# A transformer block on one core: transposes of one height, paired first maxima, and a reordered start of the expert part

## The chip, the cores and the metric

The kernel runs on one core of one Trainium2 chip. The metric is the device time of one execution in microseconds (us). The kernel before takes 390.46 us, the median of three runs (389.77 to 391.75).

## The reference

The block computes, on an input of 4 sequences of 512 tokens with 256 features in fp32:

```
xn  = layernorm(x)
qkv = xn @ Wqkv.T + b          # 16 heads of 16
att = softmax(q k / 4) v;      a = att @ out_w.T + out_b
gate = xn @ gate_w.T;          top-1 of 8 experts, capacity 320
h   = gelu(xn[slots] @ wi[e]); y = h @ wo[e]        # 256 -> 1024 -> 256
x + a + probs * y[slot of the token]
```

A token's slot in its expert is its rank among the tokens that chose this expert; 8 experts with 320 slots each make 2560 slots.

## The kernel before, in words

Each engine has its own instruction stream, written out by hand, and the streams meet in semaphores. There is no planner; the order of work is the order of the code. PE is TensorE, DVE VectorE, ACT ScalarE, POOL GpSimd, SP the queue from which most transfers are issued. Nearly every matrix product is made from three: each operand is split in a high and a low part (`_h`, `_l`), and high*high, low*high and high*low are added (`product`, lines 1090 to 1092). Splits cost an ACT copy (high) and a DVE or POOL subtraction (low).

The order on PE is as follows.

- **Start.** Weights and tokens are transposed (`turn`, line 1085, a product with the identity). Values with gate logits and 16 tiles of queries and keys (`queries_keys(n)`) are computed. ACT and DVE split each such tile into a ring of 8 places (`parts`), and SP stores it, 512 KB each, to DRAM (`parts_scratch`, line 382). DVE computes the slot of each token in two halves (`slots`, ending in `to_slot`, line 924). POOL writes zeros over all 2560 slots in DRAM (line 451, 2560 KB), waits for them, and scatters the 2048 token rows there with 16 indirect transfers (line 465).
- **Experts.** Expert 0's 320 rows are loaded from DRAM (`load_rows`, lines 342 and 344: two tiles of 128 rows and one of 64) and transposed (`turn_rows`, 6 transposes, into two PSUM banks). The transposed rows are split (`rows_high`, `rows_low`). Then 48 products (`up`, 16 for each of three terms) give the hidden layer in four steps of two banks, banks 0 and 1 or banks 6 and 7; ACT takes gelu twice and DVE subtracts. Then the next expert's rows are turned, and 48 products (`down`) give the output, which ACT copies to `yT` and PE turns back during the next expert's up part (`turn_back`). `keep_warm(n, bank)` runs n small products that nobody reads, to keep PE busy over a wait.
- **Weights of the experts** come in 4 pieces of 512 KB (`load_piece(k, e)`, from SP), each split by ACT (`split_high`) and by DVE (pieces 0 and 1) or POOL (2 and 3, line 455) (`split_low`). The products of a piece wait for its low part (`w_lo[k]`).
- **First maxima.** The attention needs each query's maximal score. Those of the first two of 16 head groups, 16 steps, are computed among the down products of experts 2 to 7 (`first_max`, table `FIRST_MAX`: after which down step i of which expert). A step is two matmuls of 48 rows and 512 columns (line 1236) in PSUM banks 4 and 5, which DVE reduces (line 976, 1.2 us). All 16 steps use this pair of banks, so each waits for the reduction of the one before (`s_red`).
- **Attention.** 16 groups, each with scores, exponentials, weighted values and projections, PE, ACT, DVE and POOL side by side. POOL loads the split queries and keys back from DRAM (`load_stack`, line 493) ahead of it. The first loads stand in POOL's stream inside the expert part.

What sets the order around the change: SP issues in the order of its code. In the kernel before, its piece loads of expert 0 stand ahead of the 16 stores, the stores from the ninth on wait until expert 0's rows have arrived (`n == RING`), and expert 1's pieces 0 and 1 follow the store n = 12, pieces 2 and 3 the last one. `hidden` shares memory with `parts`, so gelu's high output of expert 0 waits for stores. POOL's stream is: zeros, scatter, rows of experts 0 and 1, low parts of pieces 2 and 3, `load_stack(0, (0,))`, the split of the output weights, and then one low part after the other with the rest of the stack loads between them.

Of the kernel before, what the change touches and what calls it, by code (L numbers as in the profile page):

```python
# [17 lines left out]
F32 = mybir.dt.float32  # L18
# [6 lines left out]
P = 128  # L25
# [16 lines left out]
def transformer_block(nc, x_in, wqkv_in, bqkv_in, wo_in, bo_in, gate_in, wi_in, wout_in, out):  # L42
# [45 lines left out]
    with ctx:  # L88
# [147 lines left out]
        s_index = sem("s_index")  # L236
        d_scatter = sem("d_scatter")
        s_bvb, s_bvp, s_bias, s_xb = sem("s_bvb"), sem("s_bvp"), sem("s_bias"), sem("s_xb")
# [4 lines left out]
        w_lo = [sem(f"w_lo{k}") for k in range(4)]  # L243
        s_yhalf = sem("s_yhalf")
        d_xd, s_xdT, s_xdh, s_xdl = [sem(f"d_xd{n}") for n in range(4)], sem("s_xdT"), sem("s_xdh"), sem("s_xdl")
        s_h, s_gelu, s_gh, s_gl = sem("s_h"), sem("s_gelu"), sem("s_gh"), sem("s_gl")
# [74 lines left out]

        FIRST_MAX = {2: (2, 4, 7), 3: (2, 4, 7), 4: (2, 4, 7), 5: (2, 4, 7), 6: (4, 7), 7: (1, 4)}
        FIRST_OF = {e: sum(len(FIRST_MAX[i]) for i in FIRST_MAX if i < e) for e in range(E + 1)}
        assert FIRST_OF[E] == 16

# [11 lines left out]
        def load_rows(eng, e):  # L337

            rows = xd[e % 2]
            if after(e, 1):  # L340
                eng.wait_ge(s_xdT, e - 1)
            eng.dma_start(rows[:, 0:2, :], xd_d[bass.ds(e * CAP, 2 * P), :].rearrange("(t p) d -> p t d", p=P)
                          ).then_inc(rows_sem(e), 16)
            eng.dma_start(rows[0:CAP - 2 * P, 2, :], xd_d[bass.ds(e * CAP + 2 * P, CAP - 2 * P), :]
                          ).then_inc(rows_sem(e), 16)
# [6 lines left out]
        def _(sp):  # L352
# [19 lines left out]

            sp.wait_ge(d_x[B - 1], 16)
            for k in range(4):
                load_piece(k, 0)
            for n in range(N_QK):
                b, m = divmod(n, QK_TILES)
                sp.wait_ge(s_lo, n + 1)
                if n == RING:
                    sp.wait_ge(rows_sem(0), 32)  # L380
                dst = parts_d[b, m // KT].rearrange("c (m p) s -> p c m s", p=P)[:, :, m % KT, :]
                sp.dma_start(dst, parts[:, n % RING, :, :].bitcast(F32)).then_inc(d_parts[n % RING], 16)
                if n == RING + HALF:
                    load_piece(0, 1)
                    load_piece(1, 1)
# [43 lines left out]
        def _(pool):  # L429
# [16 lines left out]
            pool.iota(m_i[:], [[1, NT * E]], base=0, channel_multiplier=-1).then_inc(s_const, 1)  # L446
            pool.iota(dump_i[:], [[P, NT]], base=SLOTS, channel_multiplier=1).then_inc(s_const, 1)
            pool.wait_ge(s_pool, 4)
            pool.wait_ge(d_x[B - 1], 16)
            per = SLOTS // P  # L450
# [102 lines left out]
            for n in range(4):  # L553
                pool.wait_ge(d_parts[n], 16)
            load_stack(0, (0,))
            split_output_weights()
            pool.memset(vslot[:], 0.0).then_inc(s_vz, 1)
            for e in range(1, E - 1):
                expert(e)
                if e == 1:  # L560
                    load_stack(0, (1,))
                    load_ones(0)
                if e in (3, 4):
                    load_stack(1, (e - 3,))
                if e == 2:
# [75 lines left out]
        def _(act):  # L641
# [74 lines left out]
            act.wait_ge(s_wTh, 6)  # L716

            def rows_high(e):
                act.wait_ge(s_xdT, e + 1)
                if after(e, 0):  # L720
# [7 lines left out]
            rows_high(0)  # L728

# [88 lines left out]
        def _(dve):  # L818
# [107 lines left out]
            def split_low(k, e):  # L926
                dve.wait_ge(w_hi[k], e + 1)
                dve.tensor_tensor(piece(k, wi_l, wo_l), piece(k, raw_wi, raw_wo), piece(k, wi_h, wo_h).bitcast(F32),  # L928
                                  ALU.subtract).then_inc(w_lo[k], 1)

            def rows_low(e):
                dve.wait_ge(s_xdh, e + 1)
                dve.tensor_tensor(xdT_l[:], ps[:, row_bank(e):row_bank(e) + 2, 0:CAP], xdT_h[:].bitcast(F32), ALU.subtract
                                  ).then_inc(s_xdl, 1)
# [29 lines left out]
            rows_low(0)  # L964
            dve.wait_ge(s_bvp, 1)
# [4 lines left out]
            def reduce_max(g, c):  # L970

                dve.wait_ge(s_smax, 8 * g + c + 1)
                if c == 0 and g > 1:
                    dve.wait_ge(s_msplit, g - 1)
                slot = 2 * (place_of_max(g, c) % 3) if g > 1 else 4
                dve.tensor_reduce(negm[:, g % 2, c:HG * TB:8], ps[:, slot:slot + 2, :], AX_X, ALU.max,  # L976
# [97 lines left out]
        def _(pe):  # L1074
# [117 lines left out]
            def project_bias():  # L1192
# [6 lines left out]
                last.then_inc(s_bvp, 1)  # L1199

            def turn_rows(e):
                pe.wait_ge(rows_sem(e), 32 * max(e // 2, 1))
                if e == 1:
                    pe.wait_ge(s_lo, N_QK)
# [17 lines left out]
            keep_warm(24, 3)  # L1222
            turn_rows(0)
            keep_warm(30, 3)

# [5 lines left out]

            def row_maxima(g, c, slot):

                pr, t = divmod(c, TB)
                for half in range(2):
                    last = pe.matmul(ps[:, 2 * slot + half, :], head_pair(g, pr, half, False, MAX_ROW)[:, t * P:(t + 1) * P],  # L1236
                                     head_pair(g, pr, half, True, MAX_ROW), start=True, stop=True)
                last.then_inc(s_smax, 1)

            def first_max(n, e):  # L1240

                if n == 0:
                    pe.wait_ge(d_stack[0], 16 * STACK_LOADS)
                if n > 0:
                    pe.wait_ge(s_red, n)
                if e < E - 1:
                    pe.wait_ge(s_xdl, e + 2)
                else:
                    pe.wait_ge(s_mev, 1)
                row_maxima(*divmod(n, 8), 2)  # L1250

            def turn_back(e):
                pe.wait_ge(s_yT, e + 1)
                if e < E - 1:
                    pe.wait_ge(s_xdl, e + 2)
                    if FIRST_OF[e + 1]:
# [7 lines left out]
            def expert(e):  # L1264
# [3 lines left out]
                for i in range(FT):  # L1268
                    n = HALF * e + i // 2
                    if i % HALF == 0:  # L1270
                        pe.wait_ge(w_lo[i // HALF], e + 1)
                    if i == 0:
                        pe.wait_ge(s_xdl, e + 1)
# [20 lines left out]
                for i in range(FT):  # L1294
# [12 lines left out]
                    if i in max_at:  # L1307
                        first_max(FIRST_OF[e] + max_at.index(i), e)

# [18 lines left out]
            def max_scores(g, c):  # L1328
# [4 lines left out]
                free_slot(at)  # L1333
                row_maxima(g, c, at % 3)

# [124 lines left out]
```

## Time and profile before

| | |
|---|---|
| median of three runs | 390.46 us |
| the profiled execution's own time | 390.28 us |
| its span in the trace | 388.5 us |
| time around the span | 1.78 us |
| granted TensorE clock, mean | 0.988 |
| PE busy | 365.9 us, 94% |
| DVE, ACT, POOL busy | 72%, 65%, 53% |

The trace is of one execution. A row names the engine, the line, what is written and read, and how many instructions were merged (x6). Times are from the start of the span. A matmul's duration contains its latency, and the next one starts before it ends; what an instruction costs PE is seen from the distance of the starts, not from the duration. Text in brackets is the idle time of the engine before the instruction and what ended it.

### The profile page before, as it was taken

To read this page: it belongs to the slowest core of one execution; us is meant where nothing else is said; L and a number is where in the kernel's file an instruction comes from. 1 tells how busy PE (TensorE), PEld (TensorE's weight loads), DVE (VectorE), ACT (ScalarE), POOL (GpSimd) and SP (SyncE) were. 2 spreads that over 40 slices of the span, in tenths; PEclk is the share of its full clock that TensorE was granted. 3 is DMA by queue.
4 is the path that set the end of the run, shared out by engine and by line. 5 is a ranking of instruction groups with operands and counts; after the bars stand their busy time and mean duration, and the time that the engine had idled before them with its cause. 6 is when DMAs were issued, how large, how long until landed. Compare 5 with 4: busy or idle time off the path is not lost.

```text
span 388.5 us, 6732 instructions
## 1 busy us (share of the span) xinstructions
PE 365.9 (94%) x2551; PEld 242.1 (62%) x2551; DVE 278.9 (72%) x368; ACT 251.8 (65%) x333; POOL 204.9 (53%) x284
## 2 busy tenths in 40 slices
PE   7999989999999999999989999999899999999973
PEld 7888869999988989899963334333333433433332
DVE  3996663467847585656658998989899898998213
ACT  1656744494746455474846777787678778787960
POOL 2105773099232726322253476894978858878330
PEclk9999999999999999999999999999999999999995
DMA  6696969986836666522135242161704317020011
GB/s 231 189 358 246 317 200 321 380 285 202 245 136 193 195 193 199 204 72 72 36 81 126 57 114 53 45 140 39 198 23 118 100 45 179 2 59 2 8 49 55
DMA packets 35564, 56.03 MB, mean 144 GB/s; under 512 B 3966, under 2 KB 22412, under 8 KB 35532
## 3 DMA queue, kind: packets, MB, share of 16 engines
q1 hardware_dynamic: 26960, 34.22, 26.9%
q0 software_dynamic: 7344, 20.20, 19.1%
q10 hardware_dynamic: 1228, 1.19, 0.9%
q8 instruction: 20, 0.33, 0.3%
q14 instruction: 12, 0.10, 0.1%
HBM read 37.37 MB, written 17.83 MB: 142 GB/s over the span
## 4 chain that ended last, share of the span: by engine, by line
PE 50%; DMA 15%; issue 9%; POOL 8%; ACT 7%; DVE 7%; SPq 3%; ACTq 0%; DVEq 0%; POOLq 0%
PE ps L1360 10%; PE ps L1090 8%; PE ps L1342 8%; PE ps L1236 8%; PE ps L1092 7%; PE ps L1091 7%; DMA stack<-mrow 7%; ACT probs L792 6%; DMA slots_scratch<-zeros 4%; POOL slots_scratch L465 4%; SPq L412 3%; DVE wi_l L928 2%; POOL wo_l L455 2%; DMA b_rows<-in_L_attn_Wqkv_b 2%; PE ps L1085 2%
## 5 line engine op out<-in xcount | busy, mean ns | idle before, releaser
L976 DVE TENSOR_REDUCE negm<-ps 128x2 f32<-128x1024 f32 x128 | 151.0, 1216 | 28.8 <-PE ps L1236 28.7
L792 ACT ACTIVATE probs<-ps 128x1024 f32<-128x1024 f32 x128 | 126.0, 1025 | 36.7 <-PE ps L1342 35.1
L455 POOL TENSOR_TENSOR wo_l<-raw_wo,wo_h 128x1024 fp32r<-128x1024 f32 x16 | 38.6, 2417 | 76.2 <-ACT wo_h L682 76.2
L1360 PE MATMUL ps<-probs,vslot 128*32 128x512 f32 (+1 forms) x640 | 71.4, 519 | 0.1
L1342 PE MATMUL ps<-stack 50*128 50x512 f32 x256 | 59.3, 463 | 5.2 <-DMA stack<-mrow 4.4
L1236 PE MATMUL ps<-stack 48*128 48x512 f32 x256 | 59.7, 463 | 2.9 <-DVE negm L976 2.4
L1002 DVE TENSOR_TENSOR hidden<-g,hidden 128x640 fp32r<-128x640 f32 x32 | 32.2, 1005 | 38.0 <-ACT hidden L748 38.0
L1342 PEld LDWEIGHTS ps<-stack 50*128 50x128 f32 x256 | 23.8, 183 | 50.8 <-DVE negm L976 17.4
L493 POOL DMA_DIRECT2D stack<-parts_scratch x96 | 48.9, 524 | 1.3 <-PE ps L1092 1.3
L1236 PEld LDWEIGHTS ps<-stack 48*128 48x128 f32 x256 | 24.0, 184 | 31.1 <-ACT probs L792 14.3
L1090 PE MATMUL ps<-hidden,wo_h 128*128 128x320 f32 x128 | 41.6, 325 | 0.6 <-POOL wo_l L455 0.6
L1090 PE MATMUL ps<-xdT_h,wi_h 128*128 128x320 f32 x128 | 40.8, 319 | 0.0
L1092 PE MATMUL ps<-xdT_l,wi_h 128*128 128x320 f32 x128 | 39.6, 309 | 0.0
L1091 PE MATMUL ps<-xdT_h,wi_l 128*128 128x320 f32 x128 | 39.5, 309 | 0.0
L1092 PE MATMUL ps<-hidden,wo_h 128*128 128x320 f32 x128 | 39.5, 309 | 0.0
L1091 PE MATMUL ps<-hidden,wo_l 128*128 128x320 f32 x128 | 39.5, 309 | 0.0
L742 ACT ACTIVATE g<-ps 128x640 f32<-128x640 f32 x32 | 22.6, 706 | 21.3 <-PE ps L1092 21.3
L1360 PEld LDWEIGHTS ps<-probs,vslot 128*32 128x32 f32 x640 | 12.7, 108 | 24.7 <-issue 22.6
L599 POOL TENSOR_TENSOR acc<-prj,acc 128x512 f32<-128x512 f32 x14 | 17.9, 1280 | 18.3 <-ACT prj L783 17.5
L1090 PEld LDWEIGHTS ps<-hidden,wo_h 128*128 128x128 f32 x128 | 24.0, 187 | 4.1 <-issue 2.7
L465 POOL DMA_INDIRECT slots_scratch<-xn,to_slot x16 | 15.6, 974 | 19.3 <-DMA slots_scratch<-zeros 14.7
L682 ACT ACTIVATE wo_h<-raw_wo 128x1024 fp32r<-128x1024 f32 x16 | 17.0, 1060 | 13.3 <-PE ps L1092 7.4
(155 smaller groups left out, 635.5 us busy)
## 6 DMA issues: line engine op xcount, KB each, us to landing
stack<-parts_scratch POOLq DMA_DIRECT2D x96, 128.0 KB, 3.4
raw_wi<-in_L_ffn_wi SPq DMA_DIRECT2D x16, 512.0 KB, 5.4
raw_wo<-in_L_ffn_wo SPq DMA_DIRECT2D x16, 512.0 KB, 5.1
parts_scratch<-parts SPq DMA_DIRECT2D x16, 512.0 KB, 5.0
slots_scratch<-zeros POOLq DMA_DIRECT2D x1, 2560.0 KB, 15.9
acc<-in_L_attn_hidden_states SPq DMA_DIRECT2D x4, 512.0 KB, 5.5
expert_rows_scratch<-y_rows SPq DMA_DIRECT2D x8, 256.0 KB, 2.1
out<-acc SPq DMA_DIRECT2D x3, 512.0 KB, 3.6
```

What stands on the lines that cost most here:

```text
L455: pool.tensor_tensor(piece(k, wi_l, wo_l), piece(k, raw_wi, raw_wo), piece(k, wi_h, wo_h).bitcast(F32), ALU.subtract).then_inc(w_lo[k], 1)
L465: pool.indirect_dma_start(out=xd_d, out_offset=bass.IndirectOffsetOnAxis(ap=to_slot[:, t:t + 1], axis=0), in_=xn[:, t, :], in_offset=None) ...
L493: pool.dma_start(dst.bitcast(F32), src[half]).then_inc(d_stack[p % 4], 16)
L792: act.activation(probs[:, st, HP * pr:HP * pr + HP, :], ps[:, 2 * slot:2 * slot + 2, :], ACT.Exp, scale=SCALE).then_inc(s_exp, 1)
L976: dve.tensor_reduce(negm[:, g % 2, c:HG * TB:8], ps[:, slot:slot + 2, :], AX_X, ALU.max, negate=True).then_inc(s_red, 1)
L1002: dve.tensor_tensor(hidden[:, tiles, LOW, :], g32[:, j % 2, :, :], hidden[:, tiles, HIGH, :].bitcast(F32), ALU.subtract).then_inc(s_gl, 1)
L1090: pe.matmul(dst, wh, xh, start=first, stop=False)
L1091: pe.matmul(dst, wl, xh, start=False, stop=False)
L1092: return pe.matmul(dst, wh, xl, start=False, stop=last)
L1236: last = pe.matmul(ps[:, 2 * slot + half, :], head_pair(g, pr, half, False, MAX_ROW)[:, t * P:(t + 1) * P], head_pair(g, pr, half, True, M ...
L1342: last = pe.matmul(ps[:, 2 * (at % 3) + half, :], head_pair(g, pr, half, True, ROWS)[:, st * P:(st + 1) * P], head_pair(g, pr, half, False ...
L1360: last = pe.matmul(ps[32 * j:32 * j + 32, 6, col], vslot[:, u, st, j, :], probs[:, st, HP * pr + side, col], start=(st == 0), stop=(st == ...
```

## The change

- All six transposes of an expert's rows take 128 rows: the third tile's lower half is padding (memsets of the unused half on POOL, semaphore `s_pad`), of which nothing is read later.
- Expert 0's rows are turned and split in two halves (`turn_first_rows`, `first_rows_high`, `first_rows_low`, one feature half each), and its first products wait for one half at a time. The warming products behind the turn are 6 instead of 30.
- The first maxima run two steps in a row, the second in banks 6 and 7 (which the hidden layer uses in its up part), in experts 3 to 7 instead of 2 to 7; each step waits for the reduction of the one two back. The up part waits, before its third step, for the reductions of the experts before.
- SP loads expert 0's weight pieces after the zeros have landed. It issues the load of expert 0's rows itself, after the scatter, ahead of the store n = 10; the stores n = 8 and 9 no longer wait for those rows.
- POOL's first stack loads come one expert later.

```diff
-        FIRST_MAX = {2: (2, 4, 7), 3: (2, 4, 7), 4: (2, 4, 7), 5: (2, 4, 7), 6: (4, 7), 7: (1, 4)}
-        FIRST_OF = {e: sum(len(FIRST_MAX[i]) for i in FIRST_MAX if i < e) for e in range(E + 1)}
+        FIRST_MAX = {3: (3, 6), 4: (3, 6), 5: (3, 6), 6: (4,), 7: (4,)}
+        FIRST_OF = {e: sum(2 * len(FIRST_MAX[i]) for i in FIRST_MAX if i < e) for e in range(E + 1)}
+        FIRST_BANKS = (4, 6)
...
@@ load_rows
-            if after(e, 1):
-                eng.wait_ge(s_xdT, e - 1)
+            if e == 2:
+                eng.wait_ge(s_xdT0, KT)
+            elif after(e, 2):
+                eng.wait_ge(s_xdT, e - 2)
...
@@ SP
-            sp.wait_ge(d_x[B - 1], 16)
+            sp.wait_ge(d_zero, 16)
             for k in range(4):
                 load_piece(k, 0)
             for n in range(N_QK):
                 b, m = divmod(n, QK_TILES)
                 sp.wait_ge(s_lo, n + 1)
-                if n == RING:
+                if n == RING + 2:
+                    sp.wait_ge(d_scatter, 16 * NT)
+                    load_rows(sp, 0)
                     sp.wait_ge(rows_sem(0), 32)
...
@@ POOL
+            pool.wait_ge(s_const, 3 + 2 * E + 2)
             pool.wait_ge(s_pool, 4)
+            pool.memset(xd_even[CAP - 2 * P:P, 2, :], 0.0).then_inc(s_pad, 1)
+            pool.wait_ge(s_pad, 1)
             pool.wait_ge(d_x[B - 1], 16)
...
             pool.wait_ge(d_scatter, 16 * NT)
-            load_rows(pool, 0)
             pool.wait_ge(s_qk, N_QK)
             load_rows(pool, 1)
+            pool.memset(xd_odd[CAP - 2 * P:P, 2, :], 0.0).then_inc(s_pad, 1)
+            pool.wait_ge(s_pad, 2)
...
-            load_stack(0, (0,))
             split_output_weights()
...
-                if e == 1:
-                    load_stack(0, (1,))
+                if e in (1, 2):
+                    load_stack(0, (e - 1,))
+                if e == 2:
                     load_ones(0)
-                if e in (3, 4):
-                    load_stack(1, (e - 3,))
+                if e in (4, 5):
+                    load_stack(1, (e - 4,))
...
@@ ACT
+            def first_rows_high():
+                for kt in range(KT):
+                    act.wait_ge(s_xdT0, kt + 1)
+                    act.activation(xdT_h[:, kt, :], ps[:, row_bank(0) + kt, 0:CAP], ACT.Copy).then_inc(s_xdh0, 1)
...
@@ DVE
+            def first_rows_low():
+                for kt in range(KT):
+                    dve.wait_ge(s_xdh0, kt + 1)
+                    dve.tensor_tensor(xdT_l[:, kt, :], ps[:, row_bank(0) + kt, 0:CAP], xdT_h[:, kt, :].bitcast(F32), ALU.subtract
+                                      ).then_inc(s_xdl0, 1)
...
@@ PE
+            def turn_first_rows():
+                pe.wait_ge(s_pad, 1)
+                pe.wait_ge(rows_sem(0), 32)
+                for kt in range(KT):
+                    for r, (at, _) in enumerate(ROW_TILES):
+                        last = turn(ps[:, row_bank(0) + kt, at:at + P], xd[0][:, r, kt * P:(kt + 1) * P], ident[:])
+                    last.then_inc(s_xdT0, 1)
...
-                    for r, (at, rows) in enumerate(ROW_TILES):
-                        last = turn(ps[:, row_bank(e) + kt, at:at + rows], xd[e % 2][0:rows, r, kt * P:(kt + 1) * P], ident[0:rows, 0:rows])
+                    for r, (at, _) in enumerate(ROW_TILES):
+                        last = turn(ps[:, row_bank(e) + kt, at:at + P], xd[e % 2][:, r, kt * P:(kt + 1) * P], ident[:])
...
             keep_warm(24, 3)
-            turn_rows(0)
-            keep_warm(30, 3)
+            turn_first_rows()
+            keep_warm(6, 3)
...
@@ first_max
-                if n > 0:
-                    pe.wait_ge(s_red, n)
-                if e < E - 1:
-                    pe.wait_ge(s_xdl, e + 2)
+                if n > 1:
+                    pe.wait_ge(s_red, n - 1)
+                if n % 2:
+                    pe.wait_ge(s_gelu, HALF * e + HALF)
+                    pe.wait_ge(s_gh, HALF * e + HALF)
+                elif e < E - 1:
+                    pe.wait_ge(s_xdl, e + 1)
                 else:
                     pe.wait_ge(s_mev, 1)
-                row_maxima(*divmod(n, 8), 2)
+                row_maxima(*divmod(n, 8), FIRST_BANKS[n % 2])
...
@@ expert, the up part
+                    if i == 2 and FIRST_OF[e]:
+                        pe.wait_ge(s_red, FIRST_OF[e])
                     for kt in range(KT):
+                        if i == 0 and e == 0:
+                            pe.wait_ge(s_xdl0, kt + 1)
...
                     if i in max_at:
-                        first_max(FIRST_OF[e] + max_at.index(i), e)
+                        for n in range(2):
+                            first_max(FIRST_OF[e] + 2 * max_at.index(i) + n, e)
```

## Rows read from the trace of the kernel before

**Rows 1.** Stretches: length, busy time (instructions) by engine, clock, DMA share, GB/s.
```profile
114.00:132.00 18.00, 17.75 (x115) 15.88 (x114) 11.58 (x12) 10.27 (x15) 7.80 (x8) 1.00 0.62 187
```

**Rows 2.** Timeline of PE, expert 3: start, duration, engine, line, tiles, count, idle before.
```profile
113.90 0.81 PE L1085 MATMUL ps<-ident,yT 128*128 128x128 f32 x6
118.96 1.16 PE L1085 MATMUL ps<-ident,xd_even 128*128 128x128 f32 x6
120.29 0.30 PE L1091 MATMUL ps<-hidden,wo_l 128*128 128x320 f32 x1
125.58 0.50 PE L1236 MATMUL ps<-stack 48*128 48x512 f32 x2 [0.25 <-DVE negm L976]
132.02 0.82 PE L1085 MATMUL ps<-ident,yT 128*128 128x128 f32 x6
```

**Rows 3.** Timeline of PE, the start: eight transposes of 128 rows and what follows.
```profile
22.55 1.03 PE L1085 MATMUL ps<-ident,xn 128*128 128x128 f32 x8
23.34 0.48 PE L1090 MATMUL ps<-xT_h,wT_h 128*128 128x512 f32 x1
```

**Rows 4.** Chain of waits, in expert 7: start, time until the next piece, what.
```profile
192.39 0.15 PE ps L1092
192.54 0.43 PE ps L1236
192.97 0.35 PE ps L1090
```

**Rows 5.** Timeline of PE in the attention: pairs of matmuls back to back.
```profile
205.41 0.50 PE L1236 MATMUL ps<-stack 48*128 48x512 f32 x2
205.75 0.39 PE L1342 MATMUL ps<-stack 50*128 50x512 f32 x2
205.98 0.39 PE L1236 MATMUL ps<-stack 48*128 48x512 f32 x2
```

**Rows 6.** Chain of waits, expert 4, around the first reduction.
```profile
140.24 2.27 DVE wi_l L928 x2
142.51 1.15 DVE negm L976
```

**Rows 7.** Timeline of PE, expert 1.
```profile
89.50 0.41 PE L1090 MATMUL ps<-hidden,wo_h 128*128 128x320 f32 x1 [0.62 <-POOL wo_l L455]
```

**Rows 8.** Timeline of POOL, expert 1.
```profile
80.53 3.10 POOL L493 DMA_DIRECT2D stack<-parts_scratch  x6
```

**Rows 9.** Timeline of all engines, from the zeros to expert 0.
```profile
15.85 1.48 POOL L451 DMA_DIRECT2D slots_scratch<-zeros  x1 [12.21 <-DMA acc<-in_L_attn_hidden_states]
27.92 0.39 ACT L686 ACTIVATE vg<-ps 128x264 f32<-128x264 f32 x1
30.02 0.17 DVE L924 TENSOR_TENSOR to_slot<-c_d,dump 128x8 int32<-128x8 f32 x1
32.08 1.05 POOL L465 DMA_INDIRECT slots_scratch<-xn,to_slot  x1 [14.74 <-DMA slots_scratch<-zeros]
54.31 0.78 POOL L342 DMA_DIRECT2D xd_even<-slots_scratch  x1 [2.07 <-DMA slots_scratch<-xn,to_slot]
54.76 1.51 PE L1080 MATMUL ps<-onesb 128*128 128x128 bf16 x24
57.66 1.22 PE L1085 MATMUL ps<-ident,xd_even 128*128 128x128 f32 x6 [1.38 <-DMA xd_even<-slots_scratch]
60.62 0.39 PE L1090 MATMUL ps<-xdT_h,wi_h 128*128 128x320 f32 x1
```

**Rows 10.** DMA queues from 20 to 21 us: packets, MB, share of 16 engines.
```profile
q1 hardware_dynamic: 109, 0.15, 85.8%
```

**Rows 11.** The same from 23 to 24 us.
```profile
q0 software_dynamic: 79, 0.32, 80.1%
q1 hardware_dynamic: 79, 0.08, 22.6%
```

**Rows 12.** The same from 44 to 48 us.
```profile
q1 hardware_dynamic: 603, 1.17, 82.0%
```

More of the change, by code:

```diff
@@ L236, in transformer_block @@
         s_index = sem("s_index")
-        d_scatter = sem("d_scatter")
+        d_scatter, s_pad = sem("d_scatter"), sem("s_pad")
         s_bvb, s_bvp, s_bias, s_xb = sem("s_bvb"), sem("s_bvp"), sem("s_bias"), sem("s_xb")
@@ L244, in transformer_block @@
         s_yhalf = sem("s_yhalf")
+        s_xdT0, s_xdh0, s_xdl0 = sem("s_xdT0"), sem("s_xdh0"), sem("s_xdl0")
         d_xd, s_xdT, s_xdh, s_xdl = [sem(f"d_xd{n}") for n in range(4)], sem("s_xdT"), sem("s_xdh"), sem("s_xdl")
@@ L716, in _ @@
             act.wait_ge(s_wTh, 6)
+            def first_rows_high():
+                for kt in range(KT):
+                    act.wait_ge(s_xdT0, kt + 1)
+                    act.activation(xdT_h[:, kt, :], ps[:, row_bank(0) + kt, 0:CAP], ACT.Copy).then_inc(s_xdh0, 1)
             def rows_high(e):
-                act.wait_ge(s_xdT, e + 1)
+                act.wait_ge(s_xdT, e)
                 if after(e, 0):
@@ L727, in _ @@
                     split_high(RAW_AT.index(n), 0)
-            rows_high(0)
+            first_rows_high()
             def turn_max(g):
@@ L929, in split_low @@
                                   ALU.subtract).then_inc(w_lo[k], 1)
+            def first_rows_low():
[3 more added lines that the diff above has]
+                                      ).then_inc(s_xdl0, 1)
             def rows_low(e):
-                dve.wait_ge(s_xdh, e + 1)
+                dve.wait_ge(s_xdh, e)
                 dve.tensor_tensor(xdT_l[:], ps[:, row_bank(e):row_bank(e) + 2, 0:CAP], xdT_h[:].bitcast(F32), ALU.subtract
@@ L963, in _ @@
                     split_low(LOW_AT.index(n), 0)
-            rows_low(0)
+            first_rows_low()
             dve.wait_ge(s_bvp, 1)
@@ L974, in reduce_max @@
                     dve.wait_ge(s_msplit, g - 1)
-                slot = 2 * (place_of_max(g, c) % 3) if g > 1 else 4
+                slot = 2 * (place_of_max(g, c) % 3) if g > 1 else FIRST_BANKS[c % 2]
                 dve.tensor_reduce(negm[:, g % 2, c:HG * TB:8], ps[:, slot:slot + 2, :], AX_X, ALU.max,
@@ L1203, in turn_rows @@
                 if e == 1:
+                    pe.wait_ge(s_pad, 2)
                     pe.wait_ge(s_lo, N_QK)
@@ L1230, in turn_max, with row_maxima @@
                      ).then_inc(s_mT, 1)
-            def row_maxima(g, c, slot):
+            def row_maxima(g, c, bank):
                 pr, t = divmod(c, TB)
                 for half in range(2):
-                    last = pe.matmul(ps[:, 2 * slot + half, :], head_pair(g, pr, half, False, MAX_ROW)[:, t * P:(t + 1) * P],
+                    last = pe.matmul(ps[:, bank + half, :], head_pair(g, pr, half, False, MAX_ROW)[:, t * P:(t + 1) * P],
                                      head_pair(g, pr, half, True, MAX_ROW), start=True, stop=True)
@@ L1254, in turn_back @@
                 if e < E - 1:
-                    pe.wait_ge(s_xdl, e + 2)
+                    pe.wait_ge(s_xdl, e + 1)
                     if FIRST_OF[e + 1]:
@@ L1271, in expert @@
                         pe.wait_ge(w_lo[i // HALF], e + 1)
-                    if i == 0:
-                        pe.wait_ge(s_xdl, e + 1)
+                    if i == 0 and after(e, 0):
+                        pe.wait_ge(s_xdl, e)
                     if i == 2 and e == 0:
@@ L1333, in max_scores @@
                 free_slot(at)
-                row_maxima(g, c, at % 3)
+                row_maxima(g, c, 2 * (at % 3))
             def scores(g, k):
```

## The prediction

> **What bounds the kernel now.** I read first the stretches: in the expert part PE is busy 17.75 of 18 us at full clock, while no other engine passes two thirds [rows 1]. So a microsecond taken from PE's own stream is a microsecond gained, as long as no producer comes late. Then PE's timeline, for its period and its gaps: from one turn-back to the next 18.12 us pass (132.02 - 113.90) [rows 2], and the reader should look at the distances of starts around the two odd kinds of work, the transposes and the maxima. Then the chain of waits, which runs on PE but takes a loop over DVE once per expert: split of two weight pieces, a reduction, and the second maximum behind it [rows 6]. Last the start, where PE is through with its queries at 54.76 and expert 0 begins at 60.62 only, with warming products, an idle 1.38 us until the rows land, and a serial turn, copy and subtraction between [rows 9]. The attention, from about 199 us on, is untouched, and I take its length as constant. All sums are made in the profiled execution: 388.5 us of span and 1.78 around it, 390.28, which is 0.18 under the median of 390.46.
>
> **Transposes of one height.** Six transposes, two of them of 64 rows, take from 118.96 to the second product of the down part at 120.29, which is 1.33 us, less one product slot of 0.15: 1.18 us [rows 2, 4]. Eight of 128 rows take 0.79 us to the next start, 0.099 each [rows 3], so six take 0.59, and 0.09 more for the slower first product behind any change of kind: 0.68. Gain 0.50 us per expert, for the seven turns of experts 1 to 7 3.5 us. The bounds: 0 if the extra time is not from the height but from something all six share, and 0.5. I take 0.5, since both rows are fp32 transposes with the same identity, and only the height differs. 
>
> **Maxima in pairs.** One step now costs 0.43 + 0.35 less a product's 0.15 = 0.63 us [rows 4]. A second pair of matmuls straight behind the first follows after 0.34, and a third after 0.23 [rows 5]; I add 0.24 us for the second step, so a double step costs 0.87. The wait adds 0.31 us to the middle step of each of experts 2 to 5 (the idle 0.25 with the issue gap before it) [rows 2]. Before: 16 x 0.63 + 4 x 0.31 = 11.3 us. After: 8 x 0.87 = 7.0. Gain 4.35 us, between 2.5 (second step at 0.34, and half of the waits back) and 4.6.
> The new waits, worked out in expert 3, where the split ends at 124.39 (142.51 less the period) [rows 6]: the down part starts about 119.6, step i=3 is through at 123.2, the double runs to 124.1, and i=6 is through at 126.7. The two reductions of 1.15 us end at 125.5 and 126.7. The next double's first step needs the first, its second step (127.05) the second: both are there, the latter with 0.2 us to spare. Its own reductions end about 129.7, and the next up part's third step, which now waits for them, comes at 130.2. The gelu that frees banks 6 and 7 ended before the down part began to use them. So I charge nothing, but the cover is thin. Padding memsets on POOL lie in its 12.21 us idle wait before the zeros [rows 9] and behind the load of expert 1's rows, where the low parts that follow are wanted only in expert 0's down part, over 7 us later.
>
> **Stack loads later.** In expert 1 the products of piece 3 wait 0.62 us for POOL [rows 7], with restart about 0.9, and POOL has spent 3.10 us on the stack loads just before [rows 8]. They move behind that split. Experts 0 and 1 also see their weights earlier, as below. I take 1.0 us; bounds 0 and 1.2. In expert 2 POOL has its loads to issue (3.1 + 1.2 us) before the low part for expert 3's piece 3, which is due some 7 us later; the first maximum now comes a whole expert later, so the stack is there.
>
> **The start.** The scatter started at 32.08 because the zeros landed then; its indices were there at 30.19 [rows 9]. With the weights out of the way the zeros, now 15.9 us beside 2.1 MB, will land before 30.2, so the scatter starts at 30.25, 1.8 us earlier; its second half's indices come just in time for that. It ended at 54.3 [rows 9], so now at 52.5 with an idle queue beside it, and about 1 us later with a busy one. Busy it is: the weights (2.1 MB) now run from about 26 on, and ten stores instead of eight (5.2 MB) go ahead of the rows, all in the SP queue. At the 0.29 MB/us of a full stretch [rows 12] 7.3 MB take 25.2 us, until 51.2, and with some 2.5 us in which no store is ready, as an estimate, until 53.7. So rows issued at 53.5 land about 56, the 24 warming products end at 56.27, and I put the turn at 56.7 instead of 57.66; bounds 56.27 and 58.5.
> From turn to first product it was 2.96 us [rows 9]. Now: three transposes and their latency 0.5, ACT's half 0.44 (264 columns take 0.39 [rows 9]), DVE's half 0.45, three handovers 0.2: 1.6 us. The second half is done 0.45 later, beside the first three products. The 6 warming products end within it. So expert 0 begins at 58.3, 2.3 us earlier (bounds 0.5 and 2.75). Behind it: stores 10 to 15 and expert 1's weights have 1.05 MB less ahead of them than before, about 3 us, while they are wanted 2.8 us sooner, so they stay level.
> Where I was in doubt is when the zeros start to move. They were issued at 15.85, yet from 20 to 21 only the SP queue's packets are seen [rows 10]; from 23 on the queues alternate packet by packet, 79 to 79 [rows 11]. The Trainium skill (DMA: Bandwidth & Descriptors, Queues, rings and completion order) says that an engine takes turns between the queues it has work for. By that rule the zeros had no work ready until 22, weights or not, would again land near 29, and the weights would push the stores back, which is the rival below; if they had been held by the weights, they land near 25.
>
> **Sum.** 2.3 (start) + 3.5 (seven turns) + 4.35 (maxima) + 1.0 (expert 1) = 11.15, so a span of 377.35, an own time of 379.1, and with the 0.18 by which the median lay above it 379.3. Between the two I predict 379.2.
>
> **Rivals.**
> 1. The weights collide. If the zeros land at 29.3, the same 25.2 us end at 54.5, or 57 with the stretches in which no store is ready; PE's queries from the eighth on may also wait for their ring places. The turn comes at 58 to 58.5, and 1.5 us of the start's gain is gone: 380.7. For it: rows 10 and 11. Against: the load that POOL issued at 54.31 had landed whole by 57.66 [rows 9], so POOL's queue by itself starts within 3 us.
> 2. DVE is late. With 0.2 us of margin a slower split or POOL's work beside it makes the second double or the next up part wait 0.5 us, in three experts twice: 3 us back, 382.2. For it: the margins above. Against: the 1.15 us reductions are constant.
> 3. The turn doesn't get cheaper: the gaps were not from the height. 3.5 us less gain, 382.7. Against: rows 3.
> 4. Slower. The same queue, but the zeros land as now (32.0) and the queue carries only 0.19 MB/us beside the scatter: 7.3 MB then last until 70.4, PE stands for its ring places and then for the rows, expert 0 starts at about 72, 11.4 later than now, against 8.85 gained elsewhere: 392.9. It decides from 0.20 MB/us down. Against: rows 12 show 0.29 in a stretch as full as that.
>
> **Chances.** Forecast 0.65, rival 1 0.17, rival 2 0.08, rival 3 0.06, rival 4 0.02, and 0.02 for anything that eats the gain to within 0.5% (1.95 us, about what a measurement of this kernel can tell from no change). The range: 377.5 at the low side (turn at 56.27, double step at 0.80, expert 1 at 1.2), and at the high side 382.3, which takes in rivals 1 and 2 and leaves half of rival 3 out. Faster 0.95, same 0.02, slower 0.03.
>
> **What would show it.** The period of experts 3 to 5 falls from 18.12 to 17.15, experts 1 and 2 to about 15.5; six transposes to the second product take 0.83 instead of 1.33; no idle before the maxima; the first product of expert 0 at 58.3; the scatter starts at 30.3. Wrong if the distances at the turn stay, if PE idles before a double or before the third up step, if the rows land after 57.5, or if the attention (PE's end of expert 7 to the end) is longer than before by over 0.5 us.

## The result and the profile after

The changed kernel takes 386.39 us, the median of five runs (385.48 to 388.45), against 390.59 (389.77 to 391.76) of the kernel before on the same chip: a ratio of 0.987, interval 0.983 to 0.991. I had predicted 379.2 in a range of 377.5 to 382.3. It is faster, by 4.2 us instead of 11. Its profiled execution has a span of 386.7 and an own time of 388.45, the slowest of the five.

The page of the changed kernel: the span, the line of busy times, and the granted clock in 40 slices; below it the clock line of the kernel before. The last slice is low in both. The 6 in the seventh slice and the one in the 34th have no counterpart before.

```profile
span 386.7 us, 6692 instructions
PE 360.8 (93%) x2527; PEld 242.2 (63%) x2527; DVE 274.9 (71%) x369; ACT 252.6 (65%) x334; POOL 203.9 (53%) x284
PEclk9999996999999999999999999999999996999996
```

```profile
PEclk9999999999999999999999999999999999999995
```

The expert part came out as summed. PE's timeline in expert 3, to be laid beside [rows 2]: the transposes to the second product take 118.85 - 118.05 = 0.80 us (predicted 0.83), a double step from its start to the product behind it 0.67, no idle stands before any of them, and the period is 130.10 - 112.99 = 17.11 (predicted 17.15, before 18.12).

```profile
112.99 0.82 PE L1106 MATMUL ps<-ident,yT 128*128 128x128 f32 x6
118.05 0.82 PE L1106 MATMUL ps<-ident,xd_even 128*128 128x128 f32 x6
118.85 0.31 PE L1112 MATMUL ps<-hidden,wo_l 128*128 128x320 f32 x1
122.32 0.73 PE L1266 MATMUL ps<-stack 48*128 48x512 f32 x4
122.99 0.41 PE L1111 MATMUL ps<-hidden,wo_h 128*128 128x320 f32 x1
125.82 0.73 PE L1266 MATMUL ps<-stack 48*128 48x512 f32 x4
130.10 0.82 PE L1106 MATMUL ps<-ident,yT 128*128 128x128 f32 x6
```

The start did not come out. The timeline of all engines, beside [rows 9]:

```profile
15.63 1.67 POOL L460 DMA_DIRECT2D slots_scratch<-zeros  x1 [11.62 <-DMA acc<-in_L_attn_hidden_states]
30.50 0.17 DVE L939 TENSOR_TENSOR to_slot<-c_d,dump 128x8 int32<-128x8 f32 x1
31.53 1.05 POOL L474 DMA_INDIRECT slots_scratch<-xn,to_slot  x1 [14.24 <-DVE to_slot L939]
50.78 0.97 POOL L474 DMA_INDIRECT slots_scratch<-xn,to_slot  x1 [0.31 <-issue]
55.25 1.51 PE L1101 MATMUL ps<-onesb 128*128 128x128 bf16 x24
57.02 0.36 SPq L346 DMA_DIRECT2D xd_even<-slots_scratch  x1
57.23 0.78 POOL L346 DMA_DIRECT2D xd_odd<-slots_scratch  x1 [5.47 <-DMA slots_scratch<-xn,to_slot]
61.37 1.51 PE L1106 MATMUL ps<-ident,xd_even 128*128 128x128 f32 x6 [4.60 <-DMA xd_even<-slots_scratch]
63.38 0.60 PE L1111 MATMUL ps<-xdT_h,wi_h 128*128 128x320 f32 x1
63.78 0.47 PE L1112 MATMUL ps<-xdT_h,wi_l 128*128 128x320 f32 x1
```

The last of the 16 scatters is issued at 50.78, half a microsecond before the one of the kernel before (51.27), and yet the rows are asked for at 57.02 instead of 54.31, because the scatter lands about 57. They arrive at 61.3: the load of two tiles (256 KB) lands 2.5 us after its issue, the one of the third tile (64 KB, issued at 57.42) only after 3.8 us. POOL's load of expert 1's rows starts at 57.23, between the two, since the same late scatter releases it. PE stands idle for 4.60 us, and then its products come 0.27 us apart instead of 0.15. The stretches of 2 us say why (columns as in [rows 1], the clock behind the five busy times): 0.50 is 1.2 GHz, and it was granted from 60 to 66.

```profile
58.00:60.00 2.00, 0.00 (x0) 0.00 (x0) 0.00 (x0) 0.00 (x0) 1.92 (x4) 0.90 0.93 285
60.00:62.00 2.00, 0.64 (x3) 0.67 (x4) 0.00 (x0) 0.00 (x0) 2.00 (x2) 0.50 0.12 43
64.00:66.00 2.00, 2.00 (x9) 2.00 (x9) 0.21 (x1) 0.00 (x0) 0.00 (x0) 0.50 1.06 363
```

Where the microseconds went, by the starts of the same instructions in the two traces (after less before): first product of expert 0 +2.8, turn-back of expert 0 +3.4, of expert 1 +1.8, of expert 2 -0.9, of expert 6 -4.9, first score of the attention -5.3, end -1.8. So from the turn-back of expert 0 to the attention 8.75 us were gained, the start lost 3.4, and the attention gave back 3.5 in this execution.

### The profile page after: what moved, and what is told of

It reads as the page before. It is cut to its first block, busy times and chain, and to the rows that moved or that the text cites. A ratio compares the mean times of both kernels' runs of the same rounds, so it can differ in the third digit from the quotient of the medians.

```text
span 386.7 us, 6692 instructions
## 1 busy us (share of the span) xinstructions
PE 360.8 (93%) x2527; PEld 242.2 (63%) x2527; DVE 274.9 (71%) x369; ACT 252.6 (65%) x334; POOL 203.9 (53%) x284
## 4 chain that ended last, share of the span: by engine, by line
PE 76%; ACT 6%; DMA 6%; DVE 5%; SPq 2%; issue 2%; POOL 0%; POOLq 0%; ACTq 0%
PE ps L1111 14%; PE ps L1113 13%; PE ps L1112 13%; PE ps L1398 11%; PE ps L1380 8%; PE ps L1266 8%; ACT probs L807 5%; PE ps L1106 5%; DMA stack<-mrow 5%; DVE negm L997 3%; PE ps L1101 3%; SPq L418 2%; DMA xd_even<-slots_scratch 1%; DVE parts L959 0%; DVE xT_l L887 0%
## 5 line engine op out<-in xcount | busy, mean ns | idle before, releaser
L1398 PE MATMUL ps<-probs,vslot 128*32 128x512 f32 (+1 forms) x640 | 72.8, 528 | 0.1
L1380 PE MATMUL ps<-stack 50*128 50x512 f32 x256 | 60.1, 469 | 6.0 <-DMA stack<-mrow 4.6
L1266 PE MATMUL ps<-stack 48*128 48x512 f32 x256 | 58.4, 462 | 1.9 <-DVE negm L997 1.4
L609 POOL TENSOR_TENSOR acc<-prj,acc 128x512 f32<-128x512 f32 x14 | 17.9, 1280 | 20.8 <-ACT prj L798 20.2
L1111 PEld LDWEIGHTS ps<-xdT_h,wi_h 128*128 128x128 f32 x128 | 24.6, 192 | 0.1
## 6 DMA issues: line engine op xcount, KB each, us to landing
slots_scratch<-zeros POOLq DMA_DIRECT2D x1, 2560.0 KB, 10.3
```

What stands on the lines that cost most here:

```text
L1111: pe.matmul(dst, wh, xh, start=first, stop=False)
L1266: last = pe.matmul(ps[:, bank + half, :], head_pair(g, pr, half, False, MAX_ROW)[:, t * P:(t + 1) * P], head_pair(g, pr, half, True, MAX_R ...
L1380: last = pe.matmul(ps[:, 2 * (at % 3) + half, :], head_pair(g, pr, half, True, ROWS)[:, st * P:(st + 1) * P], head_pair(g, pr, half, False ...
L1398: last = pe.matmul(ps[32 * j:32 * j + 32, 6, col], vslot[:, u, st, j, :], probs[:, st, HP * pr + side, col], start=(st == 0), stop=(st == ...
```

## The experiments

My theory after the comparison (A): the stores n = 8 and 9, set free by the change, share the 16 DMA engines with the last scatters, which then land late, and the rows, the idle time and the clock follow. Rivals: the weights behind the zeros fill the queue (B), or the rows are slow because SP's queue carries them (C).

**e1_hold8.** 

> The changed kernel, but the stores from n = 8 on (instead of 10) wait for the scatter and for expert 0's rows. Theory A (the stores 8 and 9, in flight beside the last scatters, delay the scatter's landing to 56.9 us and so the rows to 61.4): the scatter lands about 54, the rows about 57, PE idles under 1 us before the turn, the clock doesn't fall in expert 0, and the time is 381 to 382.5. Rival B (the weights moved behind the zeros push the queue): the rows still land after 60 and the time stays at 386.

```diff
-                if n == RING + 2:
+                if n == RING:
```

383.12 us, ratio 0.979 (0.971 to 0.986); the profiled execution has a span of 379.6. SP asks for the rows at 54.30, PE turns them at 57.26 after 0.71 idle, and the clock stays. The first product follows at 58.92, 1.66 us later (predicted 1.6). One thing was new, in the last row: PE waits in expert 1 for `yT`, since ACT stood 4.15 us for an output piece of expert 1's weights ahead of it.

```profile
54.30 0.36 SPq L346 DMA_DIRECT2D xd_even<-slots_scratch  x1
57.26 0.85 PE L1106 MATMUL ps<-ident,xd_even 128*128 128x128 f32 x6 [0.71 <-DMA xd_even<-slots_scratch]
58.92 0.39 PE L1111 MATMUL ps<-xdT_h,wi_h 128*128 128x320 f32 x1 [0.48 <-DVE xdT_l L949]
76.27 1.06 ACT L692 ACTIVATE wo_h<-raw_wo 128x1024 fp32r<-128x1024 f32 x1 [4.15 <-DMA raw_wo<-in_L_ffn_wo]
77.98 0.88 PE L1106 MATMUL ps<-ident,yT 128*128 128x128 f32 x6 [1.02 <-ACT yT L783]
```

Theory A holds: with the two stores held, the scatter lands 2.7 us earlier, and the rest follows. The queues from 51 to 52 us show the sharing: in the changed kernel SP's queue is full and the scatter's (q0) gets a tenth in this microsecond (in the three that follow 36.4%, 19.1% and 40.6%),

```profile
q1 hardware_dynamic: 152, 0.31, 85.5%
q0 software_dynamic: 23, 0.03, 10.6%
```

and in e1_hold8 the scatter has the engines to itself:

```profile
q0 software_dynamic: 104, 0.29, 86.4%
q1 hardware_dynamic: 12, 0.02, 6.3%
```

The last two scatters each land 6.2 us after their issue in the changed kernel, 3.9 and 3.6 us in e1_hold8, 3.5 and 2.8 in the kernel before. The rows gain too: here POOL asks for expert 1's rows 1.45 us behind SP's request, and the third tile of expert 0 lands 2.4 us after its issue instead of 3.8.

**e2_weights_first.** 

> The changed kernel, but expert 0's weight pieces are loaded after the tokens, beside the zeros, as in the kernel before. Theory A: the scatter starts some 0.5 us later, the stores 8 and 9 still run beside its end, PE still idles about 4 to 5 us, the clock falls, and the time stays within 1 us of 386.4. Rival B: the queue is free earlier, the rows land before 58, the time is 382 or less.

```diff
-            sp.wait_ge(d_zero, 16)
+            sp.wait_ge(d_x[B - 1], 16)
```

384.80 us, ratio 0.984 (0.975 to 0.993). PE idles 4.86 us, the turn is at 60.90, the clock falls. B is out. The time is 1.6 us under the changed kernel's first median, outside the 1 us that I had allowed for A; the same kernel has 385.62 as its second median (e11_changed_again), so two medians of one kernel differ by 0.8 us here.

**e3_long_warm.** 

> The changed kernel with 94 instead of 24 warming products ahead of the turn of expert 0's rows, which cover 4 us more of PE's wait and end before the rows land at 61.4. If the fall of the clock to 0.5 from 60 to 66 us costs what its rows show (12 of the first products at 0.27 instead of 0.15 us, and 0.5 us in the turn), the time falls by 1.9 us to about 384.5, and the clock is 1.00 throughout expert 0. If the fall has another cause than the idle time, nothing changes.

```diff
-            keep_warm(24, 3)
+            keep_warm(94, 3)
             turn_first_rows()
```

383.42 us, ratio 0.977 (0.968 to 0.985). The turn is as late as ever, at 60.83, but the first product comes 1.66 us behind it, not 2.01, and the clock is 1.00 in the stretches of expert 0. The turn-back of expert 0 stands 2.25 us earlier than in the changed kernel, 0.54 of it from the earlier rows: by this pair of profiles the fall of the clock cost 1.7 us (1.9 was expected). Against the second profile of the changed kernel (e11_changed_again: turn at 61.00, turn-back at 81.09) it is 1.14 - 0.17 = 1.0 us. So the fall cost 1.0 to 1.7 us.

```profile
60.83 0.85 PE L1106 MATMUL ps<-ident,xd_even 128*128 128x128 f32 x6 [0.85 <-DMA xd_even<-slots_scratch]
62.49 0.39 PE L1111 MATMUL ps<-xdT_h,wi_h 128*128 128x320 f32 x1 [0.48 <-DVE xdT_l L949]
62.72 0.30 PE L1112 MATMUL ps<-xdT_h,wi_l 128*128 128x320 f32 x1
```

**e4_pool_rows.** 

> The changed kernel, but POOL issues the load of expert 0's rows behind the scatter, as in the kernel before; SP waits for the rows at n = 10. Theory A (the scatter's landing is late, whoever issues the load): the rows land within 1 us of 61.4, time 386 to 387. Rival C (the SP queue is slow with them, because its stores are ahead): the rows land before 60 and the time is 384.5 or less.

```diff
                 if n == RING + 2:
-                    sp.wait_ge(d_scatter, 16 * NT)
-                    load_rows(sp, 0)
                     sp.wait_ge(rows_sem(0), 32)
...
             pool.wait_ge(d_scatter, 16 * NT)
+            load_rows(pool, 0)
```

385.22 us, ratio 0.982 (0.975 to 0.988). POOL waits for the scatter until 56.95, and the turn is at 60.34, PE idle 4.15 us before it. The late scatter repeats, so rival C, which wanted the rows before 60, is out; but the turn lies just outside the 1 us that I had allowed for A, and the time below its 386 to 387. The rows took 3.4 us instead of 4.3 from the request. In this version the load of expert 1's rows is issued 1.3 us behind them, and the third tile lands 2.5 us after its issue instead of 3.8. So about 1 us of the delay belongs to the collision of the two loads, which no run isolates.

**e5_turns_only.** 

> The kernel before with one part of the change alone: the third tile of expert rows turned with 128 rows, and its padding. If the height sets the cost, each of seven turns behind expert 0's costs 0.5 us less and the time falls by 3.5 us against the kernel before; six transposes to the second product take 0.83 us instead of 1.33. Rival: the slack goes into the maxima's wait for DVE, which starts from the same gelu; then experts 2 to 5 each give back up to 0.5 us, and only 1.5 to 2 us are left.

```diff
@@ turn_rows of the kernel before, with the padding memsets
-                        last = turn(ps[:, row_bank(e) + kt, at:at + rows], xd[e % 2][0:rows, r, kt * P:(kt + 1) * P], ident[0:rows, 0:rows])
+                        last = turn(ps[:, row_bank(e) + kt, at:at + P], xd[e % 2][:, r, kt * P:(kt + 1) * P], ident[:])
```

390.74 us against 390.94, ratio 1.000 (0.996 to 1.005). The rival won, and by more than it had claimed. The turn is cheaper as in the changed kernel, but the period of expert 3 is 132.44 - 114.31 = 18.13 us, where it was 18.12: the idle time before the middle maximum grew from 0.25 [rows 2] to 0.78.

```profile
114.31 0.82 PE L1090 MATMUL ps<-ident,yT 128*128 128x128 f32 x6
125.99 0.50 PE L1243 MATMUL ps<-stack 48*128 48x512 f32 x2 [0.78 <-DVE negm L981]
132.44 0.82 PE L1090 MATMUL ps<-ident,yT 128*128 128x128 f32 x6
```

In expert 1 it was POOL's low part that took the gain (idle 1.13 instead of 0.62 [rows 7]), before it ACT's `yT` (0.75 at 79.19, none in the kernel before). Only expert 6, with two maxima, kept it: 16.64 us instead of 17.18. From the first product to the first score of the attention 0.33 us are left of seven times 0.53.

**e6_doubles_only.** 

> The kernel before with the doubled first maxima alone (two steps in a row, banks 4 and 6, experts 3 to 7). By the prediction's sum it gains 4.35 us; each double step takes 0.87 us and no idle time stands before it. Rival: the double step in banks 6 and 7 makes the next up part wait for DVE, then PE idles before the third up step and the gain is 2.5 us or less.

```diff
@@ first_max of the kernel before, the table as in the change
-                if n > 0:
-                    pe.wait_ge(s_red, n)
+                if n > 1:
+                    pe.wait_ge(s_red, n - 1)
...
-                row_maxima(*divmod(n, 8), 2)
+                row_maxima(*divmod(n, 8), FIRST_BANKS[n % 2])
```

387.86 us, ratio 0.987 (0.978 to 0.996): 3.1 us by the medians, 4.2 between the profiled spans (384.3 and 388.5); 4.35 was predicted. The agreement of the spans is partly luck: the start was 1.5 us later here, after a fall of the clock, and the wait of expert 1 was gone (0.93 us). The turn-backs from that of expert 1 on are the cleaner measure: 4.45 us gained up to expert 7's, 2.20 of it in expert 2, which has no maxima any more. The period of expert 3 is 129.92 - 112.26 = 17.66, which is 0.46 under before, and no idle stands before a double.

```profile
112.26 0.82 PE L1086 MATMUL ps<-ident,yT 128*128 128x128 f32 x6
122.13 0.73 PE L1237 MATMUL ps<-stack 48*128 48x512 f32 x4
129.92 0.27 PE L1086 MATMUL ps<-ident,yT 128*128 128x128 f32 x1
```

So the turns alone are worth nothing that the time shows, and on top of the doubles 0.55 us per expert (17.66 to 17.11).

**e7_hold8_weights_first.** 

> The changed kernel with the stores from n = 8 on held, and with expert 0's weights beside the zeros as in the kernel before. Against e1_hold8 it tells what the weights behind the zeros are worth: the scatter starts at 32.0 instead of 31.4, so it should be 0.5 us slower if the queue doesn't matter, and not slower or up to 1 us faster if the weights in the queue of the stores cost time.

```diff
@@ e1_hold8
-            sp.wait_ge(d_zero, 16)
+            sp.wait_ge(d_x[B - 1], 16)
```

383.45 us, ratio 0.978 (0.971 to 0.984); the turn is at 57.13, as in e1_hold8 (57.26). With the stores held, the order of zeros and weights does not move the start; the medians differ by 0.3 us, too little to tell. In expert 1 the two profiles do differ: the wait for `yT` is 2.00 us instead of 1.02, the clock falls behind it (0.67 from 78 to 80, 0.50 from 80 to 82), and the next turn-back comes after 17.04 us instead of 15.59. That is nearly all of the difference in span, 381.2 against 379.6. With one profile of each, the runs don't show that it belongs to the order.

**e8_hold8_pieces_early.** 

> A version made from the reasons: the changed kernel with the stores from n = 8 on held, all four weight pieces of expert 1 loaded behind the store n = 12, ahead of the last three, and 30 and 12 warming products around the first turn. In e1_hold8 PE waited 1.02 us in expert 1 for yT, behind ACT's wait of 4.15 us for the first output piece. If that is the cause, this wait is gone here and the profiled time is 1 us under that of e1_hold8: 380 to 381. Rival: the late stores then make gelu's high output wait, and nothing is gained.

```diff
@@ e1_hold8
                     load_piece(0, 1)
                     load_piece(1, 1)
-            load_piece(2, 1)
-            load_piece(3, 1)
+                    load_piece(2, 1)
+                    load_piece(3, 1)
...
-            keep_warm(24, 3)
+            keep_warm(30, 3)
             turn_first_rows()
-            keep_warm(6, 3)
+            keep_warm(12, 3)
```

381.50 us, ratio 0.972 (0.965 to 0.980), and a profiled span of 377.3, own time 379.0, faster than both kernels. The span is 2.3 us under e1_hold8's, more than the 1 us expected: 1.46 us are gained up to the turn-back of expert 0, 0.2 in expert 1, 0.6 in the attention. That turn-back has no idle before it:

```profile
56.99 0.85 PE L1106 MATMUL ps<-ident,xd_even 128*128 128x128 f32 x6 [0.48 <-DMA xd_even<-slots_scratch]
76.52 0.82 PE L1106 MATMUL ps<-ident,yT 128*128 128x128 f32 x6
```

**e9_hold12.** 

> The dose: the changed kernel with only the stores from n = 12 on held, so four stores (8 to 11) run free beside the scatter instead of two. Theory A: the scatter lands and the rows follow still later than in the changed kernel (56.9 and 61.4 us), by 1 to 4 us, PE's idle time before the turn is 6 to 8.5 us, and the time 388 to 391. If the delay were a fixed cost of the SP queue or of the scatter, the rows would land at 61.4 again.

```diff
-                if n == RING + 2:
+                if n == RING + 4:
```

390.41 us, one run. The rows are asked for at 57.21 and turned at 61.76, 0.2 and 0.4 us later than in the changed kernel; PE's idle is 5.36 us. The dose did little: the last scatter lands 6.7 us after its issue instead of 6.2, and my bounds (1 to 4 us, idle 6 to 8.5) were missed. That the time lies in the 388 to 391 I had named is luck: the turn-back of expert 0 is at 82.17 as in the changed kernel (82.20), and the rest is an attention of 194.9 us with falls of the clock. As I read it, two stores already fill the queue until the last scatter is nearly through (SP's queue is full until 55 in the changed kernel, beyond 58 here); the weak dose fits that, and does not prove it.

**e10_stack_as_before.** 

> e8_hold8_pieces_early with POOL's stack loads at the places of the kernel before. By the prediction PE waits for the low part of piece 3 in expert 1, and the distance from the turn-back of expert 0 to that of expert 1 grows from 15.4 us by 1.0 to 1.6 (the turn is now 0.5 us shorter, so the wait is longer than in the kernel before). Rival: the earlier weights of e8 give POOL enough lead, and the distance stays 15.4.

```diff
@@ e8_hold8_pieces_early
+            load_stack(0, (0,))
             split_output_weights()
...
-                if e in (1, 2):
-                    load_stack(0, (e - 1,))
+                if e == 1:
+                    load_stack(0, (1,))
...
-                if e in (4, 5):
-                    load_stack(1, (e - 4,))
+                if e in (3, 4):
+                    load_stack(1, (e - 3,))
```

380.17 us, ratio 0.969 (0.963 to 0.976), so no loss. The distance of the turn-backs of experts 0 and 1 is 91.70 - 76.32 = 15.38 us, as in e8 (15.40). POOL's low part of piece 3 ends at 85.0, and PE does not wait for it. The rival holds: with the weights early, the stack loads may stay where they were. With the loads later and pieces 2 and 3 still late, e1_hold8 had 15.59 us, so either cure seems to be nearly enough.

```profile
76.06 3.09 POOL L503 DMA_DIRECT2D stack<-parts_scratch  x6
82.59 2.41 POOL L464 TENSOR_TENSOR wo_l<-raw_wo,wo_h 128x1024 fp32r<-128x1024 f32 x1
```

**e11_changed_again.** 

> The changed kernel again, for a second profile and for a comparison on one chip with e12_e8_again. The start should repeat (PE idle 4 to 5 us, clock at half in expert 0); the fall of the clock in the attention near 320 us, which no reason of the change explains, should not be at the same place, and then the profiled time is 384 to 386.

385.62 us, ratio 0.985 (0.980 to 0.990). The start repeats (turn at 61.00, idle 4.97). In the attention the clock dips elsewhere and for a shorter time, at 0.50 from 198 to 201 us, and the page has

```profile
span 384.0 us, 6692 instructions
PEclk9999998999999999999989999999999999999995
```

**e12_e8_again.** 

> e8_hold8_pieces_early again, on the same chip as e11_changed_again. If both effects hold, its median is 4 to 6 us under that of the changed kernel.

381.16 us, ratio 0.972 (0.967 to 0.978), 4.5 us under the changed kernel on the same chip (4 to 6 were expected).

## Why the prediction was wrong

**The step that failed** is the one that put the turn of expert 0's rows at 56.7: "so now at 52.5 with an idle queue beside it, and about 1 us later with a busy one". The busy queue cost the scatter 3.4 us more of landing time (6.2 us instead of 2.8), not 1, so the rows were asked for at 57.0 and not at 53.5; and they took 4.3 us instead of my 2.5. The turn was at 61.37. The start's term, +2.3 us in the sum, came out as -2.8 at the first product and -3.4 at the turn-back of expert 0. I had counted the megabytes in SP's queue and asked when it is empty, and took the scatter's own transfers, in the other queue, as nearly free. [rows 11] already showed two queues that take turns packet by packet: a full SP queue leaves the scatters little, and, issued every 1.27 us, they then fall behind. The stretch of [rows 12], of which I had used one line, had the answer in two others: the scatter's queue moved 0.26 MB in 4 us, where a scatter of 0.13 MB every 1.27 us brings 0.41, and the scatters in flight landed after 5.6 us in the median.

```profile
q0 software_dynamic: 96, 0.26, 20.3%
slots_scratch<-xn,to_slot POOLq DMA_INDIRECT x4, 5.6
```

In the kernel before the stores were held by then, and from 50 to 51 us the scatter's queue had 89.6% of the engines' time. e1_hold8 shows it by taking the two stores away. The Trainium skill (DMA: Bandwidth & Descriptors, Queues, rings and completion order) has the rule that an engine alternates between the queues with work, which I had used on the zeros and not on the scatter. The 79 packets to 79 of [rows 11] agree with it; the 152 to 23 from 51 to 52 us are further from equal than the rule alone would have them, and why stays open. Two of the prediction's own signs of being wrong came true, rows landing after 57.5 and a longer attention.

**What followed from it.** The idle time lowered the clock to 1.2 GHz for expert 0's first products, 1.0 to 1.7 us by e3_long_warm. I had no such case among the rivals. Rival 1 pointed at the start, but its size (turn at 58 to 58.5, 380.7 us) and its mechanism were wrong: the zeros moved alone and at once, nearly all of them from 17.9 to 24.6, and had landed by 25.9, so they had been held by the weights before, which the alternation of packets in [rows 11] had not let me expect. The order of weights and zeros moves the turn by 0.1 us only (e7_hold8_weights_first).

**Also in the start:** the scatter began at 31.53, not 30.25. 0.5 us of it is a start that was later as a whole (index ready at 30.67), the other 0.86 stands between the index and the first scatter; in the kernel before only 0.3 lay between the zeros and it. What fills it stays open. The step from turn to first product was right at full clock (1.66 against 1.6).

**The maxima** were right: double steps without idle, 0.46 us per period, and 4.45 us from expert 2 to expert 7 in e6_doubles_only against the 4.35 of the sum. The margins of 0.2 and 0.5 us held in every profile.

**The turns** were right in the sum and wrong as a reason. Each costs 0.53 us less, and the whole came through (17.11 against my 17.15), but only because the doubles had removed the wait that would have taken it: alone they move no time (e5_turns_only). I should have written the two as one term.

**Expert 1** was right in size (15.39 us between the turn-backs, predicted 15.5), and its cause only half: with the weights early the stack loads may stay where they were (e10_stack_as_before).

**The attention**, which the sum took as constant, is the second step that failed: 193.0 us from its first score in the changed kernel's profile, 191.4 in e11, against 189.5 before. It took 3.5 us of the profiled gain. In the profile of the result, a wait of 1.63 us for the maxima's transfer, beside a full DMA stretch, is followed by the clock at 0.5 from 324 to 328. PE's timeline, and the stretch:

```profile
319.89 0.50 PE L1380 MATMUL ps<-stack 50*128 50x512 f32 x2 [1.63 <-DMA stack<-mrow]
```

```profile
324.00:326.00 2.00, 2.00 (x11) 0.80 (x13) 1.21 (x3) 1.28 (x2) 1.42 (x2) 0.50 0.00 0
```

Profiles without such a dip agree: 189.2 to 189.9 us in the kernel before, e1, e6, e7 and e8 (the low last slice stands in all). The others have one or two, of two kinds. In e2, e3, e9 and e11 the clock is at 0.50 for about 3 us within 197 to 202, behind the first short waits of the attention (0.54 and 0.31 us in e11). The later dips each follow a wait for the maxima's transfer: 1.24 us at 302 in e5, 1.34 at 246 in e10, 1.30 at 299 in e9, 1.58 at 251 in e4. But the same waits stand in profiles without a dip, up to 1.5 us in e1 and 1.1 in e8. So I have not shown what decides whether a dip comes, nor whether the change makes it more frequent; all four early dips are in versions with the late start. They set the spread of the times: e8's executions go from 378.07 us at a mean clock of 0.994 to 382.94 at 0.980, and its profiled execution took 379.0 where its median was 381.5.

With the one wrong store order undone and the pieces moved, the path of the prediction exists: e8's span of 377.3 is the 377.35 of the sum, with the first product at 58.65 (58.3 predicted), 8.75 us gained between the turn-back of expert 0 and the attention, and an attention of 189.3 us. That it agrees to 0.05 us is luck, of an execution without a dip; e8's medians, 381.5 and 381.16, are 2 us above the 379.2.

## What to carry to other kernels

Before letting transfers go earlier, ask which transfer with a waiter is in flight then, also in another queue. Here it got a tenth to four tenths of the engines' time, and a stream that was issued at a fixed pace fell behind. A gain on a busy engine counts only where its next wait has slack; edits that feed the same wait are one term, and have to be tried together and apart. A wait of PE that can grow is cheaply covered with products that nobody reads, for the clock's sake (e3_long_warm). Steps of another shape are best issued together: a pair saved 0.4 us here.

## What the runs showed of the hardware

- Transposes of fp32 tiles with 64 rows between others of 128 cost 0.53 us per six more than six of 128 rows, though they move less (1.33 and 0.80 us from the first transpose to the second product).
- Two maxima steps in a row cost PE about 0.85 us with both changes of shape, two apart 1.26 [rows 4].
- Idle times before the turn of 4.15 to 5.36 us (changed kernel, e2, e4, e9, e11) were each followed by 1.2 GHz; idle times of 1.38 in the kernel before and 0.48 to 1.85 in e1, e3, e5, e7 and e8 were not, but the 1.26 us of e6_doubles_only were: from 58 to 62 its clock was 0.64. In e7 a wait of 2.00 us inside expert 1 was followed by it as well. So the length of the wait alone does not decide in this range.

```profile
58.00:62.00 4.00, 4.00 (x36) 3.53 (x36) 1.16 (x2) 0.70 (x1) 3.76 (x2) 0.64 0.94 353
```

- The zeros' 2.6 MB took 10.3 us from issue to landing alone and 15.9 beside the weights; their first packet came at 17.9 alone and after 21.9 beside the 2.1 MB of weights in SP's queue.
- Where a scatter's index was the last thing it waited for, it began 0.86 us after the index was ready (changed kernel, e1, e10).
- Two loads of rows released by the same scatter, one from SP and one from POOL 0.2 us later, seem to delay each other, which no run isolates: the third tile landed 3.8 to 3.9 us after its issue in the changed kernel, e2, e3 and e11, and 2.4 to 2.6 in e1, e7, e8 and e10, where POOL's load came 1.2 to 1.5 us later.
